# Layer 2 of a four-layer graph network: row-tiled scores in one step, a column-tiled weighted sum, row sums from the exponentials, and a new order of the steps

## The chip, the cores and the metric

The kernel runs on the 8 cores of one Trainium2 chip. Each core works alone on 16 of the 128 graphs, and nothing is exchanged. The metric is the device time of the slowest core, in microseconds (us). The engines of a core are named as the profile names them: PE (TensorE, with PEld for its weight loads), DVE (VectorE), ACT (ScalarE), POOL (GpSimd) and SP (the engine whose queue issues the DMAs).

## The reference, cut to what matters

Four layers follow each other on `x` (128 graphs, 128 nodes, 256 features). Layers 0, 1 and 3 are attention with one head. Layer 2, which is changed, has eight heads of 32 features:

```python
Q = (x @ W_q + b_q).reshape(B, N, H, hd)      # H = 8 heads, hd = 32
K = (x @ W_k + b_k).reshape(B, N, H, hd)
V = (x @ W_v + b_v).reshape(B, N, H, hd)
scores = jnp.einsum('bihd,bjhd->bhij', Q, K) / jnp.sqrt(jnp.float32(hd))
a = x @ w_g[:D]
c = x @ w_g[D:]
scores = scores + (a[:, :, None] + c[:, None, :] + b_g + jnp.log(adjacency + EPS))[:, None, :, :]
attn = jax.nn.softmax(scores, axis=-1)
out = jnp.einsum('bhij,bjhd->bihd', attn, V).reshape(B, N, D)
return out + x
```

## The kernel before

A core handles its 16 graphs as 8 pairs (`G = 2`). A step is the work of one engine on one pair, and `name:pair` names it. The order of the steps is written out by hand, one table for each engine (`TENSOR_ORDER`, `SCALAR_ORDER`, `VECTOR_ORDER`, `GPSIMD_ORDER`, `SYNC_ORDER`). Each engine goes through its table strictly in that order and waits at each step for the semaphores of what it reads and overwrites (`ready`, `read_out`). The PE's results go to 8 banks of PSUM, and `BANKS` says which bank each product of each pair uses. `take_bank` waits until the last user of the bank has been read out.

For one pair the way through the network is this. Layer 0: `p0` (projection), `kb0`, `z0`, `max0`, `exp0`, `pt0` (transpose of the exponentials), `pt0c` (its copy), `pv0` (weighted sum), `x1`. Layer 1: `xt1` (transposes), `hi1` and `lo1` (the operand split in two parts), `tt1`, `xc1`, `s1`, `z1`, `max1`, `exp1`, `pt1`, `pt1c`, `pv1`, then a layer norm that ends in `x2`. Layer 2: `xt2`, `hi2`, `lo2`, `qt2`, `kt2`, `v2`, the bias `cb2` and `bias2`, and then the heads. Layer 3 (`xt3` to `pv3`, then `y`) is like layer 0.

The eight heads are handled as four quads `j`; quad `j` holds the heads `j` and `4 + j`, whose features lie in the 32 partitions `32 j` to `32 j + 31` of the two halves `c` of `qt2` and `kt2`.

- Scores (`scores2`, L504): two steps for a pair, `sc01` and `sc23`. In each, matmuls that contract over 32 rows alternate between two quads and so between two row strips of the PE array. Each quad's four products fill one bank.
- `sc0` to `sc3` on the DVE (L994) add the bias and find the negated maxima.
- `exp2_j` on ACT (L676): four exponentials of 128x128 for a quad.
- `pt2_j` (L516): four transposes into a bank, `pt2_jc` (L657) copies the bank to `ptm2`.
- Weighted sum (`weighted_sum2`, L531): for each graph `g` two steps (`a` and `b`). The probabilities of a head (128x128) are the stationary operand, and the moving one is that head's values with a column of ones behind them, 33 columns. The column of ones yields the sum of the exponentials.
- `o2_g` on the DVE: reciprocal of the sums (L1019), product (L1022), sum with the layer's input (L1030), each once for a graph.

A float32 product is issued as two matmul instructions, a transpose as one: `weighted_sum2` has 16 products and 32 matmul instructions for a pair, the scores likewise.

In the first microseconds three weight matrices of layer 2 land on one semaphore, `weights2_loaded`; whoever needs one waits for all three.

## Time and profile before

| | before |
|---|---|
| time, median of 3 runs | 239.69 us (238.56 to 242.16) |
| profiled execution, span of the slowest core | 238.9 us |
| spans of the eight cores | 233.2 to 238.9 us |
| busy, share of the span | PE 208.8 us (87%), DVE 165.2 (69%), ACT 144.9 (61%), POOL 77.3 (32%) |

The span runs from the first to the last instruction on the slowest core, core 3. The profiled execution has no time of its own beside its span; the span lies 0.8 us below the median of the three runs and inside their range. Busy time counts an engine once when its instructions overlap.

### The profile page before, as it was taken

To read this page: it belongs to the slowest core of one execution; us is meant where nothing else is said; L and a number is where in the kernel's file an instruction comes from. 1 tells how busy PE (TensorE), PEld (TensorE's weight loads), DVE (VectorE), ACT (ScalarE), POOL (GpSimd) and SP (SyncE) were. 2 spreads that over 40 slices of the span, in tenths; PEclk is the share of its full clock that TensorE was granted. 3 is DMA by queue.
4 is the path that set the end of the run, shared out by engine and by line. 5 is a ranking of instruction groups with operands and counts; after the bars stand their busy time and mean duration, and the time that the engine had idled before them with its cause. 6 is when DMAs were issued, how large, how long until landed. Compare 5 with 4: busy or idle time off the path is not lost.

```text
span 238.9 us, 5488 instructions; the slowest of 8 cores (233.2 to 238.9 us)
## 1 busy us (share of the span) xinstructions
PE 208.8 (87%) x1672; PEld 191.6 (80%) x1672; DVE 165.2 (69%) x670; ACT 144.9 (61%) x416; POOL 77.3 (32%) x76
## 2 busy tenths in 40 slices
PE   0259387989899999999999999999999999999863
...
PEclk9999589999999979999999999999999999999995
...
DMA packets 11292, 11.82 MB, mean 49 GB/s; under 512 B 1024, under 2 KB 9856, under 8 KB 11264
## 3 DMA queue, kind: packets, MB, share of 16 engines
...
q14 instruction: 14, 0.11, 0.2%
...
## 4 chain that ended last, share of the span: by engine, by line
PE 62%; DVE 5%; issue 3%; ACT 2%; DVEq 0%; POOL 0%; ACTq 0%; POOLq 0%
PE ps L402 25%; PE ps L531 12%; PE ps L478 6%; PE ps L516 6%; PE ps L504 5%; PE ps L415 3%; PE ps L489 2%; PE ps L458 2%; PE ps L468 2%; DVE xlo L827 1%; ACT e_sb L625 1%; DVE z_sb L866 1%; DVE y L928 1%; ACT xhi L607 1%; DVE t_sb L994 0%
## 5 line engine op out<-in xcount | busy, mean ns | idle before, releaser
L676 ACT ACTIVATE e_sb<-t_sb,nmax 128x128 f32<-128x128 f32 x128 | 40.2, 394 | 7.4 <-DVE nmax L994 7.3
L531 PEld LDWEIGHTS ps<-v_sb,ptm_sb 128*128 128x128 f32 x256 | 30.7, 193 | 0.7
L531 PE MATMUL ps<-v_sb,ptm_sb 128*128 128x33 f32 x256 | 30.8, 274 | 0.0
L994 DVE CUSTOM_DVE_ANT_0 t_sb<-ps,pair_bias_sb 128x128 f32<-128x128 f32 x128 | 28.9, 285 | 2.7 <-PE ps L504 2.1
L402 PE MATMUL ps<-whi,xhi 128*128 128x258 f32 x64 | 15.5, 325 | 11.7 <-DVE wlo L759 10.6
L478 PE MATMUL ps<-fp_sb,pt_sb 128*128 128x256 f32 x64 | 19.4, 430 | 5.1 <-ACT pt_sb L634 5.0
L1141 POOL TENSOR_TENSOR rstd_sb<-veps_sb,minus_half 128x2 f32<-128x2 f32 x8 | 6.8, 848 | 52.2 <-DVE veps_sb L961 52.2
L657 ACT ACTIVATE ptm_sb<-ps 128x512 f32<-128x512 f32 x32 | 18.4, 601 | 7.1 <-PE ps L516 6.8
L827 DVE TENSOR_TENSOR xlo<-ps,xhi 128x512 fp32r<-128x512 f32 x24 | 16.3, 687 | 8.8 <-ACT xhi L607 8.7
L607 ACT ACTIVATE xhi<-ps 128x512 fp32r<-128x512 f32 x24 | 14.0, 596 | 11.4 <-PE ps L415 11.1
L402 PEld LDWEIGHTS ps<-whi,xhi 128*128 128x128 f32 x64 | 10.8, 203 | 12.5 <-DVE wlo L759 10.6
L516 PE MATMUL ps<-ident,e_sb 128*128 128x128 f32 x128 | 19.5, 280 | 0.0
L504 PE MATMUL ps<-kt_sb,qt_sb 32*128 32x128 f32 x256 | 18.6, 283 | 0.8 <-DVE pair_bias_sb L1008 0.6
L1127 POOL TENSOR_TENSOR xb_sb<-x,rows 128x512 f32<-128x512 f32 x8 | 10.3, 1285 | 26.7 <-DVE y L928 26.7
L504 PEld LDWEIGHTS ps<-kt_sb,qt_sb 32*128 32x128 f32 x256 | 15.6, 186 | 3.8 <-issue 3.4
L478 PEld LDWEIGHTS ps<-fp_sb,pt_sb 128*128 128x128 f32 x64 | 12.1, 211 | 7.9 <-ACT pt_sb L634 6.1
L1121 POOL TENSOR_TENSOR x2b<-x,rows 128x512 f32<-128x512 f32 x8 | 10.3, 1288 | 21.0 <-DVE x L1030 18.6
L516 PEld LDWEIGHTS ps<-ident,e_sb 128*128 128x128 f32 x128 | 15.4, 148 | 1.3 <-issue 0.5
L415 PE MATMUL ps<-ident,x 128*128 128x128 f32 x96 | 14.5, 282 | 1.2 <-DVE x L928 0.5
L625 ACT ACTIVATE e_sb<-leaky_sb,nmax 128x128 f32<-128x128 f32 x32 | 12.5, 399 | 2.8 <-DVE nmax L880 2.8
L634 ACT ACTIVATE pt_sb<-ps 128x256 f32<-128x256 f32 x24 | 9.0, 379 | 8.5 <-PE ps L468 8.4
L1133 POOL TENSOR_TENSOR xt_sb<-xhi,xlo 128x512 f32<-128x512 f32 x8 | 10.5, 1314 | 10.3 <-DVE xlo L827 10.1
...
## 6 DMA issues: line engine op xcount, KB each, us to landing
...
```

Source lines behind the costliest of these rows:

```text
L402: last = pe.matmul(dst, left(a, c), right(b, c), start=(n == 0), stop=(n == len(terms) - 1))
L415: last = pe.transpose(bank[:, (c * G + g) * P:(c * G + g + 1) * P], src(pair)[:, g, c * P:(c + 1) * P], ident[:])
L478: last = pe.matmul(bank_of(f"pv{n}", pair)[:, g * D:(g + 1) * D], pt[n][:, g, :], values[:, g, :], start=True, stop=True)
L504: mm = pe.matmul(bank_of(f"sc{j}", pair)[:, (c * G + g) * P:(c * G + g + 1) * P], qt2[rows_of, c, g, :], kt2[rows_of, c, g, :], start=True ...
L516: last = pe.transpose(bank_of(f"pt2_{j}", pair)[:, (c * G + g) * P:(c * G + g + 1) * P], e2[:, j, c, g, :], ident[:])
L531: last = pe.matmul(bank_of(f"pv2_{g}", pair)[:, h * (HD + 1):(h + 1) * (HD + 1)], ptm2[:, j, c, g, :], v2[:, pair % 2, g, h, :], start=Tru ...
L607: act.activation(flat4(xhi[n][:]), src, ACT.Copy).then_inc(hi_done, 1)
L625: last = act.activation(e[n][:, g, :], src[:, g, :], ACT.Exp, bias=nmax[n][:, g:g + 1], accum_out=rsum[n][:, g:g + 1])
L657: act.activation(ptm2[:, j].rearrange("p c g n -> p (c g n)"), bank_of(f"pt2_{j}", pair), ACT.Copy)\
L676: last = act.activation(e2[:, j, c, g, :], t2[:, j, c, g, :], ACT.Exp, scale=-1.0, bias=nmax2[:, j, c, g:g + 1])
L827: dve.tensor_tensor(flat4(xlo[n][:]), bank_of(f"xt{n}", pair), flat4(xhi[n][:]).bitcast(F32), ALU.subtract).then_inc(drained[f"xt{n}"], 1)
L994: last = dve.tensor_tensor_reduce(t2[:, j, c, g, :], bank_of(f"sc{j}", pair)[:, (c * G + g) * P:(c * G + g + 1) * P], pair_bias2[:, pair % ...
```

## The change

The two steps of scores become one, `sc`, in which the matmuls go round all four row strips and write four banks in turn. The weighted sum becomes one step, `pv2`, in which values and probabilities change places: the stationary operand is 32 columns of values, the moving one is the 128x128 of probabilities, and quad `j` writes the partitions `32 j` to `32 j + 31`, a column strip of the array. Its result, turned on its side, is copied by ACT (`ot2c`) and transposed back by four transposes (`ot2`). The column of ones is gone; the sums come out of the exponentials (`accum_out`), and one reciprocal for a pair (`rinv2`) is taken of them. The product and the sum with the input (`o2`, `x3`) are each one instruction for both graphs. The three weight matrices get a semaphore each. All order tables and the bank table are written anew.

```diff
-            def scores2(quads):
-                def emit(pair):
-                    ...
-                            for j in quads:
+            def scores2(pair):
+                ready(pe, drained["qt2"], pair)
+                ready(pe, drained["kt2"], pair)
+                for j in range(QUADS):
+                    take_bank(pe, f"sc{j}", pair)
+                for c in range(C):
+                    for g in range(G):
+                        for j in range(QUADS):
+                            rows_of = slice(j * HD, (j + 1) * HD)
+                            mm = pe.matmul(bank_of(f"sc{j}", pair)[:, (c * G + g) * P:(c * G + g + 1) * P],
+                                           qt2[rows_of, c, g, :], kt2[rows_of, c, g, :], start=True, stop=True)
...
-                            last = pe.matmul(bank_of(f"pv2_{g}", pair)[:, h * (HD + 1):(h + 1) * (HD + 1)],
-                                             ptm2[:, j, c, g, :], v2[:, pair % 2, g, h, :], start=True, stop=True)
+            def weighted_sum2(pair):
+                ready(pe, drained["v2"], pair)
+                for j in range(QUADS):
+                    ready(pe, drained[f"pt2_{j}"], pair)
+                take_bank(pe, "pv2", pair)
+                bank = bank_of("pv2", pair)
+                for c in range(C):
+                    for g in range(G):
+                        for j in range(QUADS):
+                            last = pe.matmul(bank[j * HD:(j + 1) * HD, (c * G + g) * P:(c * G + g + 1) * P],
+                                             v2[:, pair % 2, g, c * QUADS + j, :], ptm2[:, j, c, g, :],
+                                             start=True, stop=True)
+                last.then_inc(made["pv2"], 1)
+            def output_transposes2(pair):
+                ready(pe, drained["pv2"], pair)
+                take_bank(pe, "ot2", pair)
+                bank = bank_of("ot2", pair)
+                for g in range(G):
+                    for c in range(C):
+                        last = pe.transpose(bank[:, g * D + c * P:g * D + (c + 1) * P], ot2[:, c, g, :], ident[:])
...
+                    read_out(act, s["rinv2"], pair)
...
                             last = act.activation(e2[:, j, c, g, :], t2[:, j, c, g, :], ACT.Exp, scale=-1.0,
-                                                  bias=nmax2[:, j, c, g:g + 1])
+                                                  bias=nmax2[:, j, c, g:g + 1], accum_out=rsum2[:, g, h:h + 1])
...
+            def copy_outputs2(pair):
+                ready(act, made["pv2"], pair)
+                read_out(act, made["ot2"], pair)
+                act.activation(flat4(ot2[:]), bank_of("pv2", pair), ACT.Copy).then_inc(drained["pv2"], 1)
...
+            def inverse_sum2(pair):
+                for done in exp2_done:
+                    ready(dve, done, pair)
+                read_out(dve, drained["ot2"], pair)
+                dve.reciprocal(flat(rinv2[:]), flat(rsum2[:])).then_inc(s["rinv2"], 1)
...
-                pool.wait_ge(s["weights2_loaded"], 3 * 16)
+                pool.wait_ge(s["weight2q_loaded"], 16)
...
 SCALAR_ORDER = """
-w0hi:0 hi0:0 log:0 p0c:0 hi0:1 mhi:0 log:1 chi:0 exp0:0 whi0:0 pt0c:0 whi1:0 exp0:1 p0c:1 hi0:2 pt0c:1 hi1:0 hi0:3
+w0hi:0 hi0:0 hi0:1 p0c:0 exp0:0 pt0c:0 p0c:1 exp0:1 log:0 mhi:0 pt0c:1 log:1 hi1:0 chi:0 tt1c:0 hi1:1 whi0:0 xc1c:0
```

How the order of instructions changes is shown at three places. The rows below give the line of the kernel's own file (the changed kernel has other line numbers), the operation, what it writes and reads, and how many stand in a row; a float32 product counts as one here.

First place: PE at the end of the program, from the last scores to the transposes for layer 3 of the last pair. L504 are scores, L516 transposes of exponentials (`e_sb`), L531 weighted sums, L402 a projection, L415 transposes of a layer's input, L478 a weighted sum of layer 3. Before:

```order
L504 MATMUL ps<-kt_sb,qt_sb 128x128 x8
L531 MATMUL ps<-v_sb,ptm_sb 128x33 x4
L458 MATMUL ps<-ident,qk_sb 128x128 x2
L516 MATMUL ps<-ident,e_sb 128x128 x4
L531 MATMUL ps<-v_sb,ptm_sb 128x33 x12
L516 MATMUL ps<-ident,e_sb 128x128 x12
L531 MATMUL ps<-v_sb,ptm_sb 128x33 x12
L468 MATMUL ps<-ident,e_sb 128x128 x2
L415 MATMUL ps<-ident,x 128x128 x4
L531 MATMUL ps<-v_sb,ptm_sb 128x33 x4
```

The same place in the changed kernel. L476 are the scores, L487 the transposes of exponentials, L502 the weighted sum, L513 the new transposes:

```order
L476 MATMUL ps<-kt_sb,qt_sb 128x128 x16
L389 MATMUL ps<-ident,x 128x128 x4
L487 MATMUL ps<-ident,e_sb 128x128 x12
L442 MATMUL ps<-ident,e_sb 128x128 x2
L502 MATMUL ps<-ptm_sb,v_sb 32x128 x16
L452 MATMUL ps<-fp_sb,pt_sb 128x256 x2
```

All 16 score products of the last pair now stand in one piece, and all transposes of a pair's exponentials stand ahead of its weighted sum.

Second place: ACT in the first microseconds. L615 copies the projection of layer 0, L625 are exponentials of layers 0 and 1, L634 copies a transpose, L581 and L592 round weights (`whi`), L607 rounds a transposed input, L666 is the logarithm. Before:

```order
L615 ACTIVATE fp_sb<-ps 128x512
L607 ACTIVATE xhi<-xt 128x512
L574 ACTIVATE whi_1m<-ps 128x2x256
L666 ACTIVATE log_adj_sb<-adj,adj_eps 128x256
L581 ACTIVATE whi_1c<-w_1c 128x516
L625 ACTIVATE e_sb,rsum<-leaky_sb,nmax 128x128 x2
L592 ACTIVATE whi_2q<-w_2q 128x2x256
L634 ACTIVATE pt_sb<-ps 128x256
```

After:

```order
L593 ACTIVATE fp_sb<-ps 128x512
L603 ACTIVATE e_sb,rsum<-leaky_sb,nmax 128x128 x2
L612 ACTIVATE pt_sb<-ps 128x256
L593 ACTIVATE fp_sb<-ps 128x512
L603 ACTIVATE e_sb,rsum<-leaky_sb,nmax 128x128 x2
L643 ACTIVATE log_adj_sb<-adj,adj_eps 128x256
L553 ACTIVATE whi_1m<-ps 128x2x256
```

Pair 0's exponentials and the copy of their transposes stand ahead of the rounding of all later weights.

Third place: ACT from the scores of pair 6 to the exponentials of pair 7. L676 are the exponentials of layer 2, L657 the copies of their transposes. Before:

```order
L607 ACTIVATE xhi<-ps 128x512
L657 ACTIVATE ptm_sb<-ps 128x512 x3
L676 ACTIVATE e_sb<-t_sb,nmax 128x128 x4
L615 ACTIVATE fp_sb<-ps 128x512
L676 ACTIVATE e_sb<-t_sb,nmax 128x128 x12
L625 ACTIVATE e_sb,rsum<-leaky_sb,nmax 128x128 x2
L657 ACTIVATE ptm_sb<-ps 128x512 x4
```

After (L655 exponentials, L634 copies of their transposes, L671 the copy of the weighted sum):

```order
L655 ACTIVATE e_sb,rsum_sb<-t_sb,nmax 128x128 x4
L585 ACTIVATE xhi<-ps 128x512
L603 ACTIVATE e_sb,rsum<-leaky_sb,nmax 128x128 x2
L634 ACTIVATE ptm_sb<-ps 128x512 x3
L612 ACTIVATE pt_sb<-ps 128x256
L655 ACTIVATE e_sb,rsum_sb<-t_sb,nmax 128x128 x8
L671 ACTIVATE ot_sb<-ps 128x512
L655 ACTIVATE e_sb,rsum_sb<-t_sb,nmax 128x128 x4
L634 ACTIVATE ptm_sb<-ps 128x512
L655 ACTIVATE e_sb,rsum_sb<-t_sb,nmax 128x128 x4
L634 ACTIVATE ptm_sb<-ps 128x512 x3
```

Each of the exponentials now also writes its sum, and the copies of pair 6 and the new copy stand among those of pair 7.

## Rows read from the trace of the kernel before

**Rows 1.** Span and mean granted TensorE clock, slowest core.

```profile
core 3: 238.9 us, clock 0.967
```

**Rows 2.** The page's 40 slices: busy tenths of PE, and granted clock.

```profile
PE   0259387989899999999999999999999999999863
...
PEclk9999589999999979999999999999999999999995
```

**Rows 3.** The chain that ended last, share of the span by engine.

```profile
PE 62%; DVE 5%; issue 3%; ACT 2%; DVEq 0%; POOL 0%; ACTq 0%; POOLq 0%
```

**Rows 4.** Busy time by stretch: stretch, length, busy us of each engine.

```profile
0.00:48.00 48.00, 28.14 (x159) 24.47 (x160) 24.58 (x84) 18.82 (x46) 22.90 (x27) 0.93 0.55 151
48.00:213.30 165.30, 161.62 (x1380) 150.73 (x1380) 126.10 (x535) 114.43 (x335) 51.89 (x47) 0.99 0.08 23
213.30:239.00 25.70, 19.05 (x136) 16.34 (x136) 14.48 (x55) 11.62 (x36) 2.52 (x2) 0.89 0.09 31
```

**Rows 5.** Groups by line and shape: busy us, mean ns of one | idle before.

```profile
L531 PE MATMUL ps<-v_sb,ptm_sb 128*128 128x33 f32 x256 | 30.8, 274 | 0.0
...
L657 ACT ACTIVATE ptm_sb<-ps 128x512 f32<-128x512 f32 x32 | 18.4, 601 | 7.1 <-PE ps L516 6.8 <-PE ps L531 0.3
L827 DVE TENSOR_TENSOR xlo<-ps,xhi 128x512 fp32r<-128x512 f32 x24 | 16.3, 687 | 8.8 <-ACT xhi L607 8.7
...
L1030 DVE TENSOR_TENSOR x<-o_sb,x2b 128x256 f32<-128x256 f32 x16 | 7.4, 463 | 0.6
...
L1022 DVE TENSOR_TENSOR o_sb<-ps,rinv_sb 128x256 f32<-128x256 f32 x16 | 6.8, 424 | 0.6
```

**Rows 6.** PE in order of time, at two places: start us, us, what.

```profile
103.89 1.03 PE L478 MATMUL ps<-fp_sb,pt_sb 128*128 128x256 f32 x4
104.75 0.60 PE L516 MATMUL ps<-ident,e_sb 128*128 128x128 f32 x4
...
210.45 0.51 PE L402 MATMUL ps<-whi,xhi 128*128 128x258 f32 x2
...
212.09 1.16 PE L504 MATMUL ps<-kt_sb,qt_sb 32*128 32x128 f32 x16
213.18 1.08 PE L531 MATMUL ps<-v_sb,ptm_sb 128*128 128x33 f32 x8
...
214.34 0.60 PE L516 MATMUL ps<-ident,e_sb 128*128 128x128 f32 x4
214.78 2.76 PE L531 MATMUL ps<-v_sb,ptm_sb 128*128 128x33 f32 x24
217.38 1.51 PE L516 MATMUL ps<-ident,e_sb 128*128 128x128 f32 x12
...
225.36 0.60 PE L415 MATMUL ps<-ident,x 128*128 128x128 f32 x4
```

**Rows 7.** ACT in order of time: exponentials without (L676) and with a sum.

```profile
213.40 3.61 ACT L676 ACTIVATE e_sb<-t_sb,nmax 128x128 f32<-128x128 f32 x12
216.91 0.39 ACT L625 ACTIVATE e_sb<-leaky_sb,nmax 128x128 f32<-128x128 f32 x1
...
217.29 0.39 ACT L625 ACTIVATE e_sb<-leaky_sb,nmax 128x128 f32<-128x128 f32 x1
```

**Rows 8.** DVE, ACT, POOL and PE at the start, each in order of time.

```profile
18.73 0.72 DVE L722 CUSTOM_DVE_ANT_0 e_sb<-t_sb,rows 128x256 f32<-128x256 f32 x1 [3.47 <-issue]
...
26.61 0.63 ACT L592 ACTIVATE whi_2q<-w_2q 128x512 fp32r<-128x512 f32 x1 [3.53 <-POOL w_2q L1077]
27.15 0.37 ACT L634 ACTIVATE pt_sb<-ps 128x256 f32<-128x256 f32 x1
...
25.90 0.62 POOL L1077 TENSOR_SCALAR w_2q<-w_2q 128x512 f32<-128x512 f32 x1 [6.74 <-DMA w_2v<-in_W_v_and_gate]
...
27.57 2.07 PE L478 MATMUL ps<-fp_sb,pt_sb 128*128 128x256 f32 x4 [4.00 <-ACT pt_sb L634]
...
65.02 1.16 PE L504 MATMUL ps<-kt_sb,qt_sb 32*128 32x128 f32 x16 [0.56 <-DVE pair_bias_sb L1008]
```

More of the change, by code:

```diff
@@ L75 @@
 TENSOR_ORDER = """
-p0:0 kb0:0 comb:0 p0:1 kb0:1 pt0:0 pv0:0 pt0:1 xt1:0 pv0:1 p0:2 tt1:0 kb0:2 xc1:0 xt1:1 s1:0 p0:3 pt0:2 tt1:1 pt1:0
-xc1:1 s1:1 pv1:0 pv0:2 p0:4 kb0:3 xt1:2 pt1:1 pv1:1 tt1:2 xt2:0 xc1:2 s1:2 qt2:0 kt2:0 v2:0 sc23:0 pt1:2 cb2:0 pt0:3
-xt2:1 pv1:2 sc01:0 qt2:1 kb0:4 v2:1 pt2_2:0 cb2:1 pt2_0:0 kt2:1 pv0:3 pt2_3:0 sc23:1 pt2_1:0 xt2:2 xt1:3 sc01:1
-tt1:3 pv2_1a:0 pv2_1b:0 pv2_0a:0 pv2_0b:0 pt2_3:1 xc1:3 pt2_2:1 xt3:0 s1:3 qt2:2 p3:0 pt2_1:1 kb3:0 v2:2 kt2:2 cb2:2
-pt1:3 pt2_0:1 sc23:2 pv1:3 pv2_0a:1 pv2_1a:1 pv2_1b:1 pt3:0 pv2_0b:1 pt0:4 pv3:0 pt2_3:2 pv0:4 pt2_2:2 sc01:2 xt3:1
@@ L81 @@
-xt1:4 p0:5 xt2:3 tt1:4 xc1:4 pt2_0:2 s1:4 p3:1 pt2_1:2 kb3:1 qt2:3 kb0:5 pt1:4 kt2:3 pv1:4 pv2_1a:2 pv2_0a:2 v2:3
-pv2_1b:2 sc23:3 cb2:3 pt0:5 pv2_0b:2 pt3:1 xt2:4 sc01:3 pv0:5 pv3:1 qt2:4 xt1:5 xt3:2 pt2_3:3 p0:6 pt2_2:3 p3:2
-kb0:6 xc1:5 kb3:2 tt1:5 kt2:4 s1:5 sc23:4 pt3:2 pt2_0:3 pt1:5 pt2_1:3 pt0:6 pv1:5 pv2_1a:3 pv2_1b:3 v2:4 pv3:2 cb2:4
-pv2_0a:3 p0:7 pv0:6 pt2_3:4 pv2_0b:3 pt2_2:4 xt1:6 sc01:4 xt2:5 xt3:3 kb0:7 tt1:6 xc1:6 qt2:5 s1:6 p3:3 pt2_1:4
-kb3:3 kt2:5 pt1:6 v2:5 pv1:6 cb2:5 pt3:3 sc23:5 pv3:3 pt2_0:4 sc01:5 pt0:7 pv2_1a:4 pv0:7 pv2_0a:4 pv2_0b:4 pt2_2:5
@@ L86 @@
-xt1:7 pv2_1b:4 pt2_0:5 pt2_3:5 xt2:6 xc1:7 tt1:7 xt3:4 kt2:6 s1:7 p3:4 v2:6 qt2:6 cb2:6 pt1:7 kb3:4 pt2_1:5 pv1:7
-sc23:6 pt3:4 pv2_0a:5 pv3:4 sc01:6 pv2_0b:5 pt2_2:6 xt2:7 pv2_1a:5 pv2_1b:5 kt2:7 v2:7 qt2:7 pt2_0:6 cb2:7 xt3:5
-pt2_3:6 pt2_1:6 sc23:7 p3:5 sc01:7 pv2_0a:6 kb3:5 pt2_2:7 pv2_0b:6 pv2_1a:6 pv2_1b:6 pt2_0:7 pt2_1:7 pt2_3:7
-pv2_1a:7 pv2_0a:7 pv2_0b:7 pt3:5 xt3:6 pv2_1b:7 pv3:5 p3:6 xt3:7 kb3:6 p3:7 kb3:7 pt3:6 pv3:6 pt3:7 pv3:7
+p0:0 kb0:0 p0:1 kb0:1 pt0:0 pv0:0 comb:0 xt1:0 pt0:1 pv0:1 tt1:0 xc1:0 s1:0 xt1:1 tt1:1 pt1:0 pv1:0 xc1:1 s1:1 p0:2
@@ new lines @@
+pt1:1 xt2:0 kb0:2 pv1:1 qt2:0 kt2:0 v2:0 sc:0 cb2:0 xt2:1 pt0:2 pv0:2 p0:3 v2:1 kb0:3 kt2:1 cb2:1 xt1:2 qt2:1
+pt2_3:0 pt2_1:0 pt2_0:0 pt2_2:0 sc:1 xc1:2 pv2:0 pt0:3 tt1:2 ot2:0 pv0:3 s1:2 xt3:0 p0:4 xt1:3 p3:0 pt2_3:1 kb3:0
+pt2_2:1 pt1:2 kb0:4 pt2_0:1 tt1:3 pv1:2 pt2_1:1 xc1:3 pt3:0 pv2:1 s1:3 pt0:4 ot2:1 xt2:2 pv0:4 pv3:0 xt3:1 pt1:3
+v2:2 p3:1 xt1:4 cb2:2 kb3:1 pv1:3 kt2:2 qt2:2 p0:5 sc:2 tt1:4 xt2:3 xc1:4 kb0:5 qt2:3 kt2:3 pt3:1 v2:3 pt2_0:2
+pt2_3:2 cb2:3 pt2_2:2 s1:4 sc:3 pt2_1:2 pt0:5 pv2:2 pv0:5 ot2:2 pv3:1 xt1:5 pt1:4 p0:6 xt3:2 pv1:4 pt2_0:3 tt1:5
```

202 lines of the change are left out of this document (91 added, 111 removed), and 65 rows, old and new, of tables (BANKS, PRODUCTS, SEMAPHORES).

## The prediction

> **What bounds the kernel now.** I read the spans of the cores first. The slowest, core 3, spans 238.9 us at a mean granted clock of 0.967 [rows 1]; this sum is made against that span, and the median of the runs lies 0.8 us above it. Then the 40 slices [rows 2]: PE stands at 9 from the 12th slice to the 37th. The chain of waits says the same: PE holds 62% of it, DVE 5%, ACT 2% [rows 3]. The table by stretches gives the room of the others [rows 4]. From 48 to 213.3 us PE is busy 161.6 of 165.3 us, DVE 126.1, ACT 114.4. So in the middle only PE's work counts, at the start and the end it is the chain of one pair.
>
> Busy time of PE overlaps and flatters, so I count PE's work by what an instruction adds when the next one stands behind it. That is read as the distance from one start to the next in the timeline [rows 6]. Transposes with 128 moving columns: 4 from 214.34 to 214.78, 0.11 us each. Weighted sum with 33 columns: 24 from 214.78 to 217.38, also 0.11 each, though its moving operand has a quarter of the columns. Scores: 16 from 212.09 to 213.18, 1.09 us, or 0.068 each. So two row strips run side by side: 8 rounds of 0.11 make 0.9, and 0.2 is left for going into the tiled form and out of it. The projection p3:5, 12 instructions, stands from 210.45 to the scores at 212.09, 1.64 with the 0.2 of the change of form, so 1.44; a weighted sum of another layer takes 104.75 - 103.89 = 0.86. s1 is 8 instructions like the transposes (0.9), kb0, kb3, cb2, pt0, pt1 and pt3 are 2 each (0.22), comb is 8 like those of pv0 (1.7). A pair then costs 7 x 1.44 + 3 x 0.44 (xt) + 4 x 0.44 (pt2) + 6 x 0.22 + 3 x 0.86 (pv0, pv1, pv3) + 0.9 + 2 x 1.09 (scores) + 32 x 0.11 (weighted sum) = 23.7 us. Eight pairs and 1.7 for comb are 191. Of the 238.9 us, 48 are therefore not work at full pace. By the order tables 36.6 us of work lie up to the end of sc01:0, which comes at 65.02 + 1.16 = 66.2 [rows 8]: 29.6 lost. After the end of the last scores (213.3) 16.6 us of work fill 25.6: 9 lost. The remaining 9.5 are lost in the 147 us between.
>
> **The change part by part.**
>
> *Scores in one step.* The four strips work on different rows and banks. A round of two takes the 0.11 of a single instruction now, so I take four in 0.11 too: 8 rounds and 0.2 for the change of form, 1.09 instead of 2.18 for a pair. Bounds: 0 to 1.1 saved. Minus 1.09 x 8 = 8.7 us.
>
> *Weighted sum.* Removed: 32 x 0.11 = 3.5 us for a pair. Put in: 32 instructions with 32 stationary columns and 128 moving ones, in four column strips. No row shows a column-tiled matmul. Nearest rows: the moving 128 columns alone take 0.11 (L516 in [rows 6]), so 32 one after another take 3.5 and the change of form 0.2; if four run together as the row strips do, it is 8 x 0.11 + 0.2 = 1.1. A worse end than 3.7 exists if each change of strip costs what the change of form costs (0.2, from the scores' 1.09): 6.6. I take 1.1, since the row-tiled step is the row nearest in kind. Minus 2.4 x 8 = 19.2 us. The range keeps 1.1 to 6.6.
>
> First page rule. The Trainium skill, "TensorE: Matmul & The Clock Gate", Part 3, says that a weight load overlaps a running matmul only when their row groups differ. The column strips share all rows, so by it loads and matmuls of a round would follow each other; that is the third rival below. The trace of before speaks against it for full-width matmuls: L531's stay in one row group, each has a load of its own, and still only 0.11 us lie between two of them [rows 6].
>
> Second page figure. The same part gives 2.38x for three column tiles, 0.79 of the ideal. By it, as an estimate, a round would take 0.14 instead of 0.11, and the sum would be 1.9 us higher. No run here shows it yet.
>
> *New transposes* ot2: 4 x 0.11 = 0.44 for a pair, plus 3.5 us in all. PE's work is then 191 - 8.7 - 19.2 + 3.5 = 166.6 us.
>
> *ACT.* Exponentials without a sum follow each other every 0.29 us (12 in 3.61, less the last one's overlap), with a sum every 0.38 (216.91 to 217.29) [rows 7]. That is 0.09 x 16 = 1.44 for a pair. The copy ot2c is like L657 (0.60 busy, [rows 5]), 0.5 in a row. Plus 1.9 x 8 = 15.6 us: ACT's 144.9 busy become 160.5. In the middle it now has about 128 us of work in about 145. PE covers that, with 11% to spare where there were 31%.
>
> *DVE.* Removed for a pair: 2 x (0.42 + 0.46) = 1.8 [rows 5] and one of two reciprocals. Put in: two operations on 512 columns, by L827 0.69 each: 1.4. Minus 3 us and 8 reciprocals in all, beside PE's work, worth nothing directly. But rinv2 waits for all of a pair's exponentials, and behind it in the DVE's queue stand the scores of the next pair (rinv2:6 ahead of sc2:7) and the steps of other layers. POOL and SP lose a fill and are moved a little; nobody waits for them in the middle.
>
> *New order at the start.* In pair 0's chain two waits go. z0:0 stood behind columns1, which waited 3.47 us for a weight; the copy pt0c:0 stood behind whi_2q, which waited 3.53 us for POOL, which waited for the matrix w_2v that it doesn't read [rows 8]. Without the two, pv0:0 ends near 22.5 instead of 27.57 + 2.07 = 29.6, and x1:0 begins then. What is late next is the chain itself. From x1:0 to the end of sc:0 I add the steps at their own durations: 0.6 + 0.6 + 0.7 (xt1, hi1, lo1), 3.1 (tt1, xc1), 1.0 (s1), 1.9 (z1, max1, exp1), 1.8 (pt1, pt1c, pv1), 4.2 (sum1 to x2, with POOL's rstd1), 1.9 (xt2, hi2, lo2), 4.4 (qt2, kt2, v2), 1.1 (sc) and about 3 for the half clock that the slices show there (the 5 in [rows 2]) and for queues: 25. So sc:0 ends near 48 instead of 66.2. PE has 25.2 us of work up to there, since less of the later pairs is done before: 23 lost instead of 29.6.
>
> *New order at the end.* sc:7 stands 8.2 us of PE work behind sc:6. On ACT 19.2 us stand from the first exponential of pair 6 to the last of pair 7: 32 x 0.385 for exponentials, 5 copies of exponentials and 2 of outputs, v2c, qt2c, kt2c, hi3:5, exp3:4, pt3c:4. So the last exponential comes about 1 + 19.2 - 8.2 = 12 us behind sc:7. Then follow pt2 and its copy (1.2), pv2 (1.3), ot2c (0.6), ot2 (0.6), o2 and x3 (1.4), and from xt3:7 on the same as before, 225.36 to 238.9 = 13.5 [rows 6]. Together 31 us behind the last scores, where it was 25.6. PE's work in it is 16.8: 14 lost instead of 9.
>
> *Middle.* 9.5 us were lost there. With ACT and DVE nearer to PE, I put 14, an estimate; 8 would be the old share of the shorter stretch.
>
> Sum: 166.6 + 23 + 14 + 14 = 217.6 for the span, 0.8 more for the median: **218.5 us**.
>
> **The rivals.**
>
> 1. *The column strips run one after another*, so that the change doesn't do what it says in its largest part. pv2 costs 3.7 instead of 1.1: 2.6 x 8 = 21 us more, 239.5. For it: no row shows such a step, and four moving streams from all 128 partitions are more than the row strips need, which read 32 partitions each. Against it: row strips do run together. The time would be inside the 2% of no change.
>
> 2. *The order holds it up.* ACT at 89% in the middle, in strict order, and the DVE's rinv2, which waits on ACT. Price: 10 us more than my 14, 228.5. For it: three engines are nearly level. Against: ACT still has less work than PE.
>
> 3. *Half way.* The weight load of a round is not hidden, and a round costs 0.22: 0.9 x 8 = 7 us more, 225.5. This is what the page's rule above would come to.
>
> 4. *Slower.* Each change of column strip empties the array, at the 0.2 us of a change of form: pv2 costs 6.6, 5.5 x 8 = 44 us more, 262. The change becomes slower than before from 0.11 us for an instruction of pv2 on (3.8 us for a pair), where all that the rest gives is used up. For it: the 0.2 of the scores. Against it: changes between row strips cost nothing that can be seen.
>
> **How the numbers follow.** Chances: my forecast 0.62, rival 1 0.12, rival 2 0.09, rival 3 0.12, rival 4 0.05. My forecast alone reaches from 209 (the old share of losses, a shorter tail) to 226. The range goes on to 240 to take in rivals 1 to 3; about 1 in 10 is left out. About 2% (4.8 us) is what a measurement of this kernel can tell from no change. Faster by more than that, under 234.9: forecast, rivals 2 and 3, less their edges, 0.80. Within 2%: rival 1 and an edge, 0.14. Slower: 0.06.
>
> **What the profile after would show.** pv2: 32 instructions of shape 32x128, and from its first start to the next step's about 1.1 us; 3.7 means rival 1, 2.0 rival 3, 6.6 rival 4. sc: 32 instructions in about 1.1 us. Exponentials with sums every 0.38 us and ACT near 160 us busy. The first weighted sum of pair 0 (27.57 before) near 21, sc:0 ending near 48, the last exponential of layer 2 some 31 - 19 = 12 us behind sc:7. PE below 9 in more of the middle slices than before. The prediction is wrong in size if PE's waits for ACT and DVE in the middle pass 15 us, or if the granted clock is below 9 tenths in more slices of the middle than the one with a 7 now [rows 2].

## The result, and the profile after

The changed kernel takes **222.06 us** at the median (221.28 to 236.38 in 4 runs). The kernel before took 239.12 us on the same chip (238.46 to 242.16). The ratio is 0.9287, with a 95% interval from 0.9233 to 0.934. The 236.38 is an execution in which the cores of one die had a lower clock; such ones, of either kernel, stand in the medians and are left out of the ratios.

The profiled execution took 221.59 us. The slowest core, core 4, spans 219.8 us. This line answers to [rows 1]:

```profile
core 4: 219.8 us, clock 0.991
```

The same two rows of the 40 slices as in [rows 2]. From the 12th slice to the 34th (187 us) PE stands at 9 but for two slices, where before none fell below 9 from the 12th to the 37th:

```profile
PE   0056986869899999999999999989998999786862
...
PEclk9999999997999999999999999999999999999999
```

The chain of waits by engine, the row that answers to [rows 3]. It could be followed over less than a quarter of the span here, so I read nothing from its shares:

```profile
PE 14%; ACT 5%; issue 2%; DVE 2%; DVEq 0%; ACTq 0%
```

Busy time by stretch on core 4, cut at the end of sc:0 (56.6) and the end of sc:7 (190.6), with the columns of [rows 4]:

```profile
0.00:56.60 56.60, 35.27 (x219) 30.42 (x220) 31.98 (x102) 22.00 (x56) 20.73 (x26) 0.97 0.44 120
56.60:190.60 134.00, 128.84 (x1309) 119.95 (x1310) 111.13 (x476) 117.08 (x429) 50.62 (x46) 1.00 0.10 29
190.60:220.00 29.40, 19.66 (x180) 15.46 (x178) 16.95 (x68) 18.83 (x69) 5.04 (x4) 0.99 0.11 37
```

In the middle PE is still the busiest, 128.8 of 134.0 us, and ACT now follows at 117.1. The two new steps of layer 2 on PE in order of time, at pair 0 of the weighted sum and at pair 7, as [rows 6]:

```profile
70.76 0.40 PE L376 MATMUL ps<-whi_1c,xlo 128*128 128x258 f32 x2
71.09 1.08 PE L502 MATMUL ps<-ptm_sb,v_sb 128*32 128x128 f32 x32
72.11 0.44 PE L442 MATMUL ps<-ident,e_sb 128*128 128x128 f32 x2
...
189.43 1.17 PE L476 MATMUL ps<-kt_sb,qt_sb 32*128 32x128 f32 x32 [0.98 <-DVE o_sb L1005]
190.54 0.66 PE L389 MATMUL ps<-ident,x 128*128 128x128 f32 x4
...
201.47 0.66 PE L487 MATMUL ps<-ident,e_sb 128*128 128x128 f32 x4 [0.93 <-ACT e_sb L655]
...
203.10 1.08 PE L502 MATMUL ps<-ptm_sb,v_sb 128*32 128x128 f32 x32 [0.54 <-ACT ptm_sb L634]
```

The weighted sum's 32 instructions take 72.11 - 71.09 = 1.02 us from their start to that of the next step, where 32 took 3.5 [rows 6]. The scores take 190.54 - 189.43 = 1.11 for 32 instructions, where 16 took 1.09.

The starts inside the step at 71.09 can be read by cutting the timeline off within it, here at 71.20, 71.30 and 71.40. The count grows by four each 0.11 us, one for each strip:

```profile
71.09 0.32 PE L502 MATMUL ps<-ptm_sb,v_sb 128*32 128x128 f32 x4
71.09 0.43 PE L502 MATMUL ps<-ptm_sb,v_sb 128*32 128x128 f32 x8
71.09 0.54 PE L502 MATMUL ps<-ptm_sb,v_sb 128*32 128x128 f32 x12
```

Exponentials with sums on ACT follow each other every 190.01 - 189.62 = 0.39 us (0.29 without, [rows 7]):

```profile
189.62 0.41 ACT L655 ACTIVATE e_sb<-t_sb,nmax 128x128 f32<-128x128 f32 x1
189.92 0.22 ACT L655 ACTIVATION_READ_ACCUMULATOR e_sb<-t_sb,nmax 128x1 f32 x1
190.01 0.41 ACT L655 ACTIVATE e_sb<-t_sb,nmax 128x128 f32<-128x128 f32 x1
...
200.91 0.41 ACT L655 ACTIVATE e_sb<-t_sb,nmax 128x128 f32<-128x128 f32 x1
```

The start of pair 0 on PE, in the place of [rows 8]. Between the first weighted sum and the turned x of layer 1 stands comb (L367), and ahead of the transposes of pair 0's layer 1 (39.07) stands pair 1's product with M, from 37.57:

```profile
23.43 2.08 PE L452 MATMUL ps<-fp_sb,pt_sb 128*128 128x256 f32 x4 [0.47 <-ACT pt_sb L612]
25.29 3.27 PE L367 MATMUL ps<-t_sb 128*128 128x256 f32 x8
28.40 0.60 PE L389 MATMUL ps<-ident,x 128*128 128x128 f32 x4
...
34.30 1.05 PE L463 MATMUL ps<-xt_sb,tt_sb 128*128 128x128 f32 x8
...
37.57 0.48 PE L376 MATMUL ps<-xhi,whi_1m 128*128 128x256 f32 x2 [1.78 <-ACT xc_sb L593]
...
39.07 0.38 PE L442 MATMUL ps<-ident,e_sb 128*128 128x128 f32 x2
40.43 1.13 PE L452 MATMUL ps<-xc_sb,pt_sb 128*128 128x256 f32 x4 [0.98 <-ACT pt_sb L612]
...
46.84 0.66 PE L389 MATMUL ps<-ident,x 128*128 128x128 f32 x4 [0.43 <-DVE x L962]
...
55.39 1.17 PE L476 MATMUL ps<-kt_sb,qt_sb 32*128 32x128 f32 x32
```

One core is a thin sample for the start: in this very run the first weighted sum of pair 0 begins between 18.0 us (core 5) and 23.4 us (core 4). So for each run I read four marks on all 8 cores and took their mean. "Start" is the time to the end of pair 0's scores (sc:0; in the kernel before sc01:0, the later of the two steps), "middle" from there to the end of the last pair's scores, "end" the rest.

| run | first weighted sum begins | start | middle | end | mean span |
|---|---|---|---|---|---|
| before | 25.1 | 63.7 | 146.1 | 25.2 | 234.9 |
| after | 20.9 | 52.6 | 135.5 | 29.3 | 217.4 |
| old_product | 20.2 | 51.2 | 152.4 | 40.5 | 244.1 |
| old_product_wide | 20.4 | 51.3 | 147.0 | 33.8 | 232.1 |
| strips_in_blocks | 20.0 | 51.3 | 142.6 | 31.7 | 225.6 |
| sc_two_strips | 20.0 | 51.7 | 137.6 | 29.5 | 218.8 |
| no_sums | 20.7 | 52.5 | 136.3 | 28.6 | 217.3 |
| before_own_waits | 23.6 | 63.0 | 147.2 | 25.1 | 235.4 |
| start_earlier | 21.3 | 60.9 | 136.3 | 29.2 | 226.4 |
| columns_under_comb | 20.7 | 59.3 | 135.3 | 29.2 | 223.9 |
| first_pair_first | 22.2 | 57.0 | 136.6 | 29.2 | 222.8 |
| pt1_ahead | 19.7 | 50.9 | 136.3 | 29.2 | 216.5 |
| start_rewritten | 21.2 | 51.9 | 136.2 | 29.3 | 217.4 |

Of the 17.5 us between the first two rows, 11.1 come from the start and 10.6 from the middle, and 4.1 go back at the end. The 11.1 are no gain of the start by themselves: up to this mark PE had 36.6 us of work before and has 25.2 now.

How far two such means can be trusted, six rows say: after, old_product, old_product_wide, strips_in_blocks, sc_two_strips and no_sums have the same order at the start, and lie between 20.0 and 20.9 at the first weighted sum and between 51.2 and 52.6 at the end of the start. A difference of about 1 us between two rows says nothing.

### The profile page after: what moved, and what is told of

It is laid out like the page before. It is cut to its first block and busy times, and to the rows that moved or that the text cites. A ratio compares the mean times of both kernels' runs of the same rounds, so it can differ in the third digit from the quotient of the medians.

```text
span 219.8 us, 5659 instructions; the slowest of 8 cores (213.7 to 219.8 us)
## 1 busy us (share of the span) xinstructions
PE 183.8 (84%) x1704; PEld 165.8 (75%) x1704; DVE 160.1 (73%) x646; ACT 157.9 (72%) x552; POOL 76.4 (35%) x75
## 5 line engine op out<-in xcount | busy, mean ns | idle before, releaser
L655 ACT ACTIVATE e_sb<-t_sb,nmax 128x128 f32<-128x128 f32 x128 | 49.6, 396 | 1.8 <-DVE nmax L975 1.7
L655 ACT ACTIVATION_READ_ACCUMULATOR e_sb<-t_sb,nmax 128x1 f32 x128 | 24.9, 195 | 0.0
L1108 POOL TENSOR_TENSOR xb_sb<-x,rows 128x512 f32<-128x512 f32 x8 | 10.4, 1302 | 37.8 <-DVE y L909 35.7
L1088 POOL TENSOR_TENSOR xlo<-xt,xhi 128x512 fp32r<-128x512 f32 x8 | 10.4, 1304 | 28.7 <-ACT xhi L585 28.7
L452 PE MATMUL ps<-fp_sb,pt_sb 128*128 128x256 f32 x64 | 18.1, 410 | 2.5 <-ACT pt_sb L612 2.5
L487 PE MATMUL ps<-ident,e_sb 128*128 128x128 f32 x128 | 18.2, 275 | 1.3 <-ACT e_sb L655 0.9
L634 ACT ACTIVATE ptm_sb<-ps 128x512 f32<-128x512 f32 x32 | 17.7, 596 | 0.5 <-PE ps L487 0.4
L487 PEld LDWEIGHTS ps<-ident,e_sb 128*128 128x128 f32 x128 | 14.6, 141 | 2.5 <-ACT e_sb L655 1.4
L452 PEld LDWEIGHTS ps<-fp_sb,pt_sb 128*128 128x128 f32 x64 | 11.5, 198 | 5.4 <-ACT pt_sb L612 3.8
L603 ACT ACTIVATE e_sb<-leaky_sb,nmax 128x128 f32<-128x128 f32 x32 | 12.5, 398 | 3.0 <-DVE nmax L861 3.0
L1096 POOL TENSOR_TENSOR xb_sb<-x,rows 128x512 f32<-128x512 f32 x8 | 10.5, 1315 | 10.5 <-DVE x L909 10.4
L376 PE MATMUL ps<-wlo,xhi 128*128 128x258 f32 x64 | 13.9, 301 | 0.0
L1122 POOL TENSOR_TENSOR rstd_sb<-veps_sb,minus_half 128x2 f32<-128x2 f32 x8 | 5.9, 732 | 23.0 <-DVE veps_sb L942 23.0
L376 PE MATMUL ps<-whi,xlo 128*128 128x258 f32 x64 | 13.8, 300 | 0.0
## 6 DMA issues: line engine op xcount, KB each, us to landing
w_2v<-in_W_v_and_gate SPq DMA_DIRECT2D x1, 258.0 KB, 10.6
```

Source lines behind the costliest of these rows:

```text
L376: last = pe.matmul(dst, left(a, c), right(b, c), start=(n == 0), stop=(n == len(terms) - 1))
L452: last = pe.matmul(bank_of(f"pv{n}", pair)[:, g * D:(g + 1) * D], pt[n][:, g, :], values[:, g, :], start=True, stop=True)
L487: last = pe.transpose(bank_of(f"pt2_{j}", pair)[:, (c * G + g) * P:(c * G + g + 1) * P], e2[:, j, c, g, :], ident[:])
L603: last = act.activation(e[n][:, g, :], src[:, g, :], ACT.Exp, bias=nmax[n][:, g:g + 1], accum_out=rsum[n][:, g:g + 1])
L634: act.activation(ptm2[:, j].rearrange("p c g n -> p (c g n)"), bank_of(f"pt2_{j}", pair), ACT.Copy)\
L655: last = act.activation(e2[:, j, c, g, :], t2[:, j, c, g, :], ACT.Exp, scale=-1.0, bias=nmax2[:, j, c, g:g + 1], accum_out=rsum2[:, g, h:h ...
```

## The experiments

Every ratio below is to the kernel before on the same chip.

### The weighted sum alone, turned back

```
- last = pe.matmul(bank[j * HD:(j + 1) * HD, ...], v2[:, pair % 2, g, c * QUADS + j, :], ptm2[:, j, c, g, :], ...)
+ h = c * QUADS + j
+ last = pe.matmul(bank[:, g * D + h * HD:g * D + (h + 1) * HD], ptm2[:, j, c, g, :], v2[:, pair % 2, g, h, :], ...)
```

The transposes ot2 go, the rest of the order stays.

> The changed kernel with the weighted sum turned back: probabilities stationary, 32 columns of values moving, one step; ACT's copy stays, the transposes back are gone. Theory A (PE's work still sets the middle of the program, so the gain is the 2.5 us for a pair that the column strips save): PE's step goes from 1.0 to 3.5 us, less 0.44 for the transposes, so 2.1 us for a pair, and the time rises by 8 x 2.1 = 16.6 us, to about 239. Theory B (ACT is now the engine that sets the middle, so a shorter weighted sum was worth little): the time rises by less than half of that, under 8 us, to at most 230.

Measured: 250.18 us, ratio 1.046 (1.0407 to 1.0512). The step takes 70.70 - 67.21 = 3.49 us on core 7, the slowest, instead of 1.02:

```profile
67.21 3.65 PE L503 MATMUL ps<-v_sb,ptm_sb 128*128 128x32 f32 x32
70.70 0.42 PE L442 MATMUL ps<-ident,e_sb 128*128 128x128 f32 x2
```

Less the 0.44 of the transposes, seven pairs make 14 us; the middle grows by 17. The end grows by 11 us too, and the time lies 11 us above the higher of the two theories. The windows of core 4 show what neither had: the granted clock. In the stretch from 200 us on it is 0.74, so between its two levels, 1.2 and 2.4 GHz, it stood at the lower one for about half of the time, while PE was busy 31 of 35 us. On the eight cores it is 0.74 to 0.80 there:

```profile
60.00:200.00 140.00, 136.80 (x1177) 130.01 (x1176) 101.86 (x421) 105.76 (x379) 45.64 (x41) 0.95 0.08 23
200.00:235.00 35.00, 31.25 (x209) 29.30 (x209) 14.83 (x67) 21.06 (x81) 2.49 (x2) 0.74 0.03 8
```

### The same with 128 moving columns

```
- ptm2[:, j, c, g, :], v2[:, pair % 2, g, h, :]                                  # 32 columns moved
+ ptm2[:, j, c, g, :], v2[:, pair % 2, g, c * QUADS:(c + 1) * QUADS, :]          # 128 columns moved
```

The four products of a half and a graph write the same 128 columns, so the output is not the reference's.

> The run old_product (probabilities as weights) with the values of all four heads of a group moved past each block of probabilities, 128 columns in place of 32; the heads overwrite one another, so the output of layer 2 is not the reference's. TensorE's step keeps its 32 products. Theory A (a product of that form takes the 0.11 us of its weight load, whatever it moves up to 128 columns, and the half clock in old_product came with products that move only 32 columns): the step takes 3.5 us as before, the clock stays at 0.96 or more, and the time is 237 to 242 us. Rival B (the clock falls because the weight-bound step stalls everything else): clock 0.90 to 0.95 again, 248 to 252 us.

Measured: 235.98 us, ratio 0.9868 (0.9822 to 0.9914): 14 us less, with four times the columns moved. The step takes 70.14 - 66.56 = 3.58 us on core 3, 0.11 for each of the 32 again:

```profile
66.56 3.73 PE L502 MATMUL ps<-v_sb,ptm_sb 128*128 128x128 f32 x32
70.14 0.38 PE L442 MATMUL ps<-ident,e_sb 128*128 128x128 f32 x2
```

The clock is back, on core 4 in the same two stretches (0.89 to 0.98 on the eight cores from 200 us on):

```profile
60.00:200.00 140.00, 135.81 (x1229) 128.96 (x1231) 107.32 (x443) 111.19 (x402) 45.73 (x41) 1.00 0.08 23
200.00:235.00 35.00, 24.80 (x202) 20.86 (x197) 17.20 (x69) 20.34 (x76) 5.04 (x4) 0.98 0.09 31
```

Theory A holds, with the time 1 us below its range: the narrow products cost no more time each, and the half clock came with them. The kernel before has nearly the same narrow products (33 columns), mostly in groups of 8 to 24, at a mean clock of 0.97 [rows 1]. In its first two pairs 32 stand in a row too, and the one 7 in the middle of its clock [rows 2] begins at the end of the first such block, on core 3:

```profile
79.91 3.96 PE L531 MATMUL ps<-v_sb,ptm_sb 128*128 128x33 f32 x32
...
83.20:86.40 3.20, 3.20 (x17) 3.20 (x17) 1.06 (x3) 1.37 (x4) 1.23 (x2) 0.50 0.02 5
```

Two other cores show the same at the end of that block, five do not. So a block of 32 doesn't always lower the clock, and whether its length is what matters wasn't tried: no version with the products spread was run.

So the turned product is worth, at a clock that holds, 235.98 to 222.06, 14 us. On the means of the cores 11.5 us of that are in the middle and 4.5 in the end, and the start gives 1.3 back.

### The strips one after another

```
- for c in range(C):                 + for j in range(QUADS):
-     for g in range(G):             +     for c in range(C):
-         for j in range(QUADS):     +         for g in range(G):
```

> The changed kernel with the loop over j outermost in the weighted sum: eight products in the same column strip follow one another, then the next strip; same 32 products, same places. Theory A (the step takes 1.0 us because neighbouring products sit in different column strips and run side by side): in blocks the step takes 32 passes of 0.11 us, 3.5 us, as the scores' and the weighted sum's unchanged steps of before would have it for one strip at a time; 8 steps of 2.5 us more, less what PE's 2 to 3 us of waiting around each takes up: 235 us, 12 to 20 above the changed kernel. Rival B (a pass of 32 columns is short whatever its neighbour is, since the values, 32 wide, are loaded in a quarter of the time): the step stays under 1.5 us and the time within 3 us of the changed kernel.

Measured: 230.94 us, ratio 0.9668 (0.9605 to 0.973), 9 above the changed kernel. The same 32 products in another order, on core 3, the slowest:

```profile
66.71 0.40 PE L376 MATMUL ps<-whi_1c,xlo 128*128 128x258 f32 x2
67.04 2.46 PE L502 MATMUL ps<-ptm_sb,v_sb 128*32 128x128 f32 x32
69.44 0.44 PE L442 MATMUL ps<-ident,e_sb 128*128 128x128 f32 x2
```

69.44 - 67.04 = 2.4 us a step: under the 3.5 that theory A gave, well above rival B's 1.5. A's mechanism stands, its number does not. The starts inside the step say why. Cut off at 67.10, 67.20 and 67.30, all within the first strip's eight:

```profile
67.04 0.30 PE L502 MATMUL ps<-ptm_sb,v_sb 128*32 128x128 f32 x1
67.04 0.41 PE L502 MATMUL ps<-ptm_sb,v_sb 128*32 128x128 f32 x2
67.04 0.52 PE L502 MATMUL ps<-ptm_sb,v_sb 128*32 128x128 f32 x3
```

Inside a strip a product still takes 0.11 us, as in old_product_wide with 128 stationary columns: the narrower stationary operand saves nothing. But the second strip begins at 67.51, when the first has three of its eight still to start, and so at each border, at 67.98 and 68.45. (The trace doesn't name a product's strip. At these three times and at 67.04 stands a product of 0.30 us, and all others take 0.27.) So blocks are not one strip after another; some three products of each two neighbours still run side by side. Of the 2.5 us that a pair saves, all come from strips side by side: 8 rounds of four where there were 32 products, at 0.11 us either way.

### The scores in two strips at a time

```
- for c in range(C): for g in range(G): for j in range(QUADS):
+ for quads in ((0, 1), (2, 3)): for c in range(C): for g in range(G): for j in quads:
```

> The changed kernel with the scores of two strips alternating first and then those of the other two, in one step: PE's step should go from 1.1 to 2.0 us. Theory A (PE sets the middle): 0.9 x 8 = 7 us slower, about 229. Theory B (ACT sets it): under 3.5 us slower. If four strips never ran side by side, the step stays at its length and so does the time.

Measured: 223.96 us, ratio 0.9339 (0.9281 to 0.9397). This step on core 0, the slowest, takes 1.65 us to the next start, against 1.11 with four strips:

```profile
65.10 1.72 PE L474 MATMUL ps<-kt_sb,qt_sb 32*128 32x128 f32 x32
66.75 0.51 PE L376 MATMUL ps<-whi_1c,xhi 128*128 128x258 f32 x2
```

That is under the 2.0 us that was expected, for the same reason as in strips_in_blocks: the rounds of the first two strips start at 65.10, 65.32, 65.43, 65.54 and 65.65, each 0.11 behind the other after the first, and the other two strips begin at 65.66, with the first two not at their end. In the changed kernel the rounds of four start at 189.43, 189.62, 189.73 and 189.84, again 0.11 apart. So a round of two or of four takes 0.11 us, and the 0.2 of the prediction is what the first round and the step's end add to 8 x 0.11. Of the 2.18 - 1.11 = 1.07 us that the scores save for a pair, 0.9 are eight rounds less and 0.2 one change of form less.

The time fits neither theory's reason. The steps are 8 x 0.54 = 4.3 us longer, the middle grows by 2.1 us on the mean and the ratio by less than its interval. That was what theory B gave if ACT set the middle, and no_sums rules ACT out. In strips_in_blocks and old_product_wide too the middle grows by 2.6 and 3.3 us less than seven longer steps add up to: PE sets it, and its waits take up the first 2 to 3 us.

### The exponentials without their sums

```
- act.activation(..., accum_out=rsum...)     # 16 for a pair
+ act.activation(...)                        # and rsum a constant
```

> The changed kernel without the sums of layer 2's exponentials: they are left out, and a constant stands in their place. ACT loses 128 reads of the accumulator, 0.09 us each behind one another, 12 us in all. Theory A (PE sets the middle, ACT matters only in the last pairs): 2 to 5 us faster, of which some 2 to 3 behind the last scores, where 32 exponentials of pairs 6 and 7 stand in ACT's way. Theory B (ACT sets the middle): 9 to 12 us faster.

Measured: 222.28 us in the profiled execution, ratio 0.9273 (0.9217 to 0.9328), as the changed kernel's 0.9287. The sums are left out, so the output is not the reference's. ACT is busy 147.9 us instead of 157.9, and nothing comes of it: the end is 0.7 us shorter, the middle not at all. Neither theory's price is there, mine (2 to 5 us) no more than the rival's. ACT doesn't set this kernel's pace.

### The waits for the weights alone, in the kernel before

```
- act.wait_ge(s["weights2_loaded"], 3 * 16)
+ act.wait_ge(s[f"weight{name}_loaded"], 16)          # and so on POOL; a semaphore for each weight
```

> The kernel before, with a semaphore of its own for each weight of layer 2 in place of one for the three: this part of the change alone. The prediction took from the start the wait for the last of them on GpSimd and ScalarE. Theory A (the start after it is a chain of pair 0 that this wait delays): the first weighted sum of layer 0 comes 3 to 4 us earlier and the time falls by 2 to 4 us, to 236. Theory B (as the changed kernel's start suggests, what is won ahead of this product is lost again behind it, by other waits): the first weighted sum comes 3 to 4 us earlier, and the whole within 1.5 us of before.

Measured: 238.03 us, ratio 0.9974 (0.9939 to 1.0009). The first weighted sum comes 1.5 us earlier on the mean of the cores, where both theories had 3 to 4, and pair 0's scores 0.7 us, which is within what two such means can differ by. Theory B for the whole: no gain to be seen. The wait was in [rows 8] and long, 3.5 us, but its removal is nearly all given back to the next steps.

### The start, in five orders

Each of these changes only the order in the first 50 us. "A ahead of B" is a swap in an engine's table. The first, with the changes of ACT's table left out here:

```
PE   - p0:0 kb0:0 p0:1 kb0:1 pt0:0 pv0:0 comb:0 xt1:0 ... xt1:1 tt1:1 pt1:0 pv1:0
PE   + p0:0 kb0:0 comb:0 pt0:0 p0:1 pv0:0 kb0:1 xt1:0 ... xt1:1 pt1:0 tt1:1 pv1:0
DVE  - x1:0 columns1:0 bias1:0 mlo:0 lo1:0
DVE  + mlo:0 rinv0:0 qk0:1 x1:0 z0:1 max0:1 columns1:0 bias1:0 lo1:0
DVE  - rinv1:0 cols3:0 sum1:0
DVE  + x2:0 max1:1 cols3:0 flag1:1 rinv1:1 qk0:2 lo2:0
```

> The changed kernel with another order of the first steps: comb ahead of pt0:0 in PE's idle time, x1:0 and hi1:0 ahead of pair 1's steps, pt1:0 ahead of tt1:1, cols3 behind x2:0. Theory C (the start is set by pair 0's own chain with steps of pair 1 in it): sc:0 ends 3 to 4 us earlier than in the changed kernel, and the total falls by 1 to 3 us. Theory D (the start is set by how much work PE finds, not by this chain): sc:0 earlier, total the same within 1 us.

Measured: 230.93 us, ratio 0.9653 (0.961 to 0.9695), 9 us slower than the changed kernel. DVE of core 4 shows why. Between x1:0 (24.29) and its low half (28.97) lie pair 1's scores and the five sums over the columns (L703), which the changed kernel does while PE is at comb:

```profile
24.29 0.88 DVE L909 SCALAR_TENSOR_TENSOR x<-ps,rinv_sb,xb_sb 128x256 f32<-128x256 f32 x2 [0.70 <-PE ps L452]
25.09 0.60 DVE L847 SCALAR_TENSOR_TENSOR z_sb<-ps,qk_sb,neg_sb 128x128 f32<-128x128 f32 x2
...
27.24 0.42 DVE L703 CUSTOM_DVE_ANT_0 e_sb<-t_sb,rows 128x256 f32<-128x256 f32 x1
...
28.97 0.69 DVE L808 TENSOR_TENSOR xlo<-ps,xhi 128x512 fp32r<-128x512 f32 x1
```

The second moves those sums under comb and the low half ahead of pair 1:

> The start of the run start_earlier, with one more move: VectorE's sums for the columns of layer 1 (five passes, 2.9 us) go ahead of the low half of M, where VectorE stood idle for 4.6 us while TensorE formed M, and the second pair's maximum goes behind the first pair's low half. Theory A (start_earlier lost its time because these sums, which the changed kernel hides under M's product, lay bare between x and its low half, TensorE idled 4 us there, and its clock then fell to half): the first scores of layer 1 come 3 to 5 us earlier than in start_earlier, at 31 to 35 us in the span, the half clock there goes, and the time is 222 to 226 us. Rival B (TensorE's clock falls there whatever the order, since the start has too little work for it): half clock at 25 to 35 us stays and the time is 229 us or more.

Measured: 228.87 us, ratio 0.96 (0.9547 to 0.9653). Scores of layer 1 begin at 35.0 on the mean instead of 36.9, where theory A wanted 3 to 5 us: A's cause is there and is a part only. PE now waits 3.05 us for ACT, which does pair 1's exponentials ahead of pair 0's copies, and half clock remains.

The third puts both products and the scores of layer 1 of pair 0 ahead of pair 1's transposes and weighted sum of layer 0 on PE, and its copies ahead on ACT:

> The start of the run columns_under_comb with the second pair out of the first one's way: on TensorE both products of layer 1 and its scores go ahead of the second pair's transposes and weighted sum of layer 0, on ScalarE the copies of the product with M ahead of the second pair's exponentials, on VectorE the low half of the weights of C and the first pair's row, sum and maximum ahead of the second pair's. Theory A (in the two earlier starts the second pair's exponentials and weighted sum, which moved in ahead of the copies, took the place of the removed cover, 3 us of waiting for ScalarE): scores of layer 1 at 29 to 31 us, first scores of layer 2 end at 50 to 54 us, time 219 to 223 us, as the changed kernel. Theory B (what the second pair no longer does early it has to do later, and the half clock comes wherever the start has gaps): first scores of layer 2 end at 55 us or later, or the time stays at 225 us or more although they come earlier.

Measured: 226.88 us, ratio 0.9458 (0.9397 to 0.9518). Scores of layer 1 begin at 29.6 on the mean, as A said (29.5 to 30.6 in the six runs with the changed kernel's start). But the first scores of layer 2 end at 57.0: theory B. On core 5, the slowest, DVE does the sums for layer 3 (cols3) behind x2:0. On ACT the rounding of layer 3's weights (L570) waits for them and stands ahead of pair 0's high half (hi2:0, at 51.77), and pair 0's low half waits for that until 52.38:

```profile
47.16 1.37 DVE L703 CUSTOM_DVE_ANT_0 y<-w,rows 128x256 f32<-128x256 f32 x1
...
51.23 0.63 ACT L570 ACTIVATE whi<-w 128x516 fp32r<-128x516 f32 x1 [2.17 <-DVE w L703]
...
52.38 0.69 DVE L808 TENSOR_TENSOR xlo<-ps,xhi 128x512 fp32r<-128x512 f32 x1 [1.08 <-ACT xhi L585]
```

The fourth is the changed kernel with one swap, pt1:0 ahead of tt1:1 on PE, and their copies likewise on ACT:

> The changed kernel with one move in its start: the first pair's transposes of layer 1 go ahead of the second pair's product with M on TensorE, and their copy ahead of its copies on ScalarE, so the first pair's chain no longer stands behind the second's. Theory A (the start is the chain of the first pair): the input of layer 2 is turned 1 to 1.5 us earlier and the time falls by 0 to 1.5 us, to 221. Theory B (the start's length is set by how much work TensorE can fit into its gaps): the second pair comes later by as much, and the time is equal or up to 2 us more.

Measured: 221.03 us, ratio 0.9275 (0.9225 to 0.9324), not to be told from the changed kernel. The first scores end 1.7 us earlier on the mean, but 1.2 of that are there at the first weighted sum already, which stands ahead of the swap.

The fifth is the third with the bare pieces moved that the traces had shown. New order:

```
PE   pt0:1 pv0:1 pt1:0 xt1:1 pv1:0 tt1:1 xc1:1 s1:1 xt2:0 p0:2
ACT  exp1:0 pt1c:0 hi1:1 whi0:0 tt1c:1 hi0:2 xc1c:1 whi1:0 hi2:0
DVE  sum1:0 stats1:0 mean1:0 gam1:0 x2:0 row1:1 z1:1 max1:1 lo2:0 ... cols3:0
POOL wlo0:0 rstd1:0 lo0:2 wlo1:0
```

> The start of the run first_pair_first, with what was bare in it moved: VectorE's sums for the weights of layer 3 go behind the first pair's low half for layer 2; the first pair's exponentials, transposes and weighted sum of layer 1 go ahead of the second pair's work on ScalarE and TensorE, its input of layer 2 ahead of the third pair's projection, and on GpSimd its reciprocal deviation ahead of the third pair's low half. Theory A (the start is a chain of the first pair and every step of others or of constants that stands in it bare adds its length): scores of layer 1 at 30 us, input of layer 2 turned at 38 to 41 us (43.1 on the mean of the cores in the changed kernel), first scores of layer 2 end at 47 to 50 us (52.6), and the time falls by 1 to 5 us, to 217 to 221. Theory B (the length of the start is set by the sum of what all engines have to do in it, and TensorE, kept waiting, runs at the half clock): first scores of layer 2 end at 52 us or later, and the time is 222 us or more.

Measured: 221.36 us, ratio 0.9265 (0.9208 to 0.9321), the changed kernel's time. The input of layer 2 is turned at 41.2 on the mean, a little later than A asked (43.1 in the changed kernel, 42.0 to 43.2 in the six runs with its start); the first scores end at 51.9 (52.6), neither A's 50 nor quite B's. Middle and end together take 164.5 to 165.8 us in all six orders of this start, so what a start costs or saves comes through whole; and none of the six has its first scores' end before 50.9. What holds it there was not settled.

## Why the prediction was right in the whole, and where a step missed

Forecast 218.5, measured 222.06, so 3.6 us too low, inside the forecast's own range. I take its steps against core 4's span of 219.8, with the 166.6 us of work that it counted. 219.8 - 166.6 = 53.2 lost, where 51 were predicted: start 56.6 - 25.2 = 31.4 (23 predicted), middle 134.0 - 124.4 = 9.6 (14), end 29.2 - 17 = 12.2 (14).

- **Work on PE.** Right, in its parts too. Scores 1.11 (1.09 predicted), weighted sum 1.02 (1.1), ot2 0.44. Rounds of four start 0.11 us apart in both steps, as the sum had it. The 0.2 for the change of form fits the scores; in the weighted sum 1.02 - 8 x 0.11 = 0.14 are left for it.
- **Rival 1**, strips one after another, is ruled out by the 1.02 us. Its price was not measured as it stood, since strips_in_blocks (9 us) still lets neighbouring strips overlap; 32 products that do follow one another take 3.58 us in old_product_wide, and it had 3.7 with the change of form.
- **Rival 3** is out: a round takes 0.11 us and not 0.22. The Trainium skill, "TensorE: Matmul & The Clock Gate", Part 3, lets a weight load overlap a running matmul only when their row groups differ. All of these share their rows, and on core 4 eight loads have begun by 71.20, while the first four products (71.09, 0.30 us each) still run; so the measurement decides against it for column strips. By the same part's 2.38x for three column tiles my sum would have been 1.9 us higher, an estimate; the run shows no such extra. The loads, cut off at 71.20:

```profile
71.09 0.16 PEld L502 LDWEIGHTS ps<-ptm_sb,v_sb 128*32 128x32 f32 x8
```

- **Rival 2**, ACT as the bound, is out by no_sums: 10 us of ACT's work removed, no time gained. Its 160.5 us busy were predicted, 157.9 measured. DVE, busy 111.1 of the middle's 134.0 us, was not relieved in any run.
- **Rival 4** is out: four products in four strips start within the same 0.11 us.
- **The start: the step that failed.** "From x1:0 to the end of sc:0 I add the steps at their own durations ... 25", and therefore "23 lost instead of 29.6". The terms listed there come to 24.3, and x1:0's own 0.9 is not among them. From x1:0 (pv0:0's start at 20.9 on the mean, and 1.9) to the end of sc:0 it took 52.6 - 22.8 = 29.8, not 25, and sc:0 ends at 52.6, not 48 (56.6 on the slowest core). I had added pair 0's chain as if nobody else stood in its queues. On core 4 it took 31.1 us: to the end of lo1:0 5.7 where the sum had 1.9, z1:0 to exp1:0 3.0 (1.9), pt1:0 to pv1:0 3.2 (1.8), sum1:0 to x2:0 5.1 (4.2), and from the end of lo2:0 to the scores 6.5 (4.4), in part at the half clock. The order tables put comb ahead of xt1:0 (3.1 us on PE, 25.29 to 28.40 above, of which xt1:0 waits 2.0) and tt1:1 ahead of pt1:0 (1.5 us, of which 0.7 bare). When a piece was moved away, another took its place: columns1, pair 1's exponentials, cols3.
- **Ahead of x1:0 the number was right in part by luck.** pv0:0 begins at 20.9 on the mean, "near 21", but that came from 27.57 less the two waits, 7 us together, and 27.57 is core 3, the latest of the eight; the mean before was 25.1. So the new start gave 4.2 us there, not 7. The waits for the weights alone, in before_own_waits, gave 1.5 at the first weighted sum and 0.7 at the first scores.
- **The losses on the means of the cores.** Start 63.7 - 36.6 = 27.1 before and 52.6 - 25.2 = 27.4 after: no gain at all where I had 6.6. Middle 146.1 - 137.8 = 8.3 and 135.5 - 124.4 = 11.1, end 25.2 - 16.6 = 8.6 and 29.3 - 16.8 = 12.5: both grow, by less than the 4.5 and 5 that I had.
- **The end.** 29.2 us behind the last scores, 31 predicted; the last exponential ends at 201.3, 10.7 us behind sc:7 (12).

The errors partly cancel: +8.4 at the start, -4.4 in the middle, -1.8 at the end make the 2.2 us between the spans. The other 1.4: the median stands 2.3 us above core 4's span, and I had added 0.9 to the 217.6, rounding included.

No version clearly beats the changed kernel: pt1_ahead and start_rewritten lie a microsecond below it, within the measurement.
